# Graph layer and routed experts: graph results cross engines a step later, two groups routed at once, roots on ACT

### Which function is being tuned?

```python
# graph layer, on layernorm(x)
h = einsum('bnf,fu->bnu', xn, W_msg)
msg_sum = einsum('bij,biu->bju', adj, h)
deg = sum(adj, axis=1)
messages = where(deg > 0, msg_sum / maximum(deg, 1.0), 0.0)
x = x + relu(xn @ W_upd + messages + bias)
# routed feed-forward, on the 8192 tokens; the router sees x before its layernorm
probs = softmax(x @ Wr + br); top_p, top_idx = top_k(probs, 2)
weights = top_p / top_p.sum()
xe = layernorm(x) * ln_g[e] + ln_b[e]
y[e] = gelu(xe @ W1[e] + b1[e]) @ W2[e] + b2[e]
out = x + weights[0] * y[top_idx[0]] + weights[1] * y[top_idx[1]]
```

### Which lines change?

The number of steps grows by three. The second normalization, the logits and the low half of a group move to the step behind its residual. Experts and places are found for two groups (16 graphs) at once, three and four steps behind; scatters follow from the fourth step on. ACT takes a square root of all three lines of variances at the end of its step, and DVE makes the inverse of it, with one Newton step, at the start of the next. POOL computes e to the gap's power, which was an Exp on ACT. The residual is written over UH instead of to T. W1 and W2 are loaded from SP's queue behind the first X and ADJ. The W1 products are split over two steps, and so are the largest values; the all-reduce comes a step later and the scales one more. X has 4 slots instead of 3, SR 6 instead of 4. Three PSUM banks become one tile, so that the degrees are read in one instruction.

```diff
+PAIR = 2
+BG = PAIR * G
+BATCHES = STEPS // PAIR
...
-            for j in range(-2, STEPS + 2):
+            for j in range(-3, STEPS + 4):
                 step(j)
         def group(n):
             return 0 <= n < STEPS
+        def batch(j, behind):
+            b = (j - behind) // PAIR
+            return b if (j - behind) % PAIR == 0 and 0 <= b < BATCHES else None
...
+        def lines(j):
+            return slice(0 if group(j) else 2, 3 if group(j + 3) else 2)
+        def steps_before(j, some):
+            return sum(some(i) for i in range(-3, j))
+        def has_roots(j):
+            return group(j) or group(j + 3)
...
+            for n in range(2):
+                load_x(n)
+                load_adj(n)
+            for n in range(2, SLOTS_X):
+                load_x(n)
+            sp.dma_start(w1f[:], W1.rearrange("e d h -> d e h")).then_inc(w1_in, 16)
+            for e in range(2):
+                sp.dma_start(w2f[:, e * 4:(e + 1) * 4], W2[e * 4:(e + 1) * 4].rearrange("e (c p) d -> p e c d", p=P))\
+                    .then_inc(w2_in, 16)
+            for n in range(2, SLOTS_X):
+                load_adj(n)
+            for n in range(SLOTS_X, STEPS):
+                load_x(n)
+                load_adj(n)
...
+            def scatter(n):
+                b = n // PAIR
+                pool.wait_ge(pos_ready, b + 1)
+                for g in range(G):
+                    k = n % PAIR * G + g
+                    pool.indirect_dma_start(rows[:, :], bass.IndirectOffsetOnAxis(ap=pos[:, b % 2, k:k + 1], axis=0),
+                                            SR[:, n % SLOTS_SR, g, :], None).then_inc(scattered[n % SLOTS_SR], 16)
+            def tokens_of(n):
+                if n >= SLOTS_SR:
+                    landed(pool, n - SLOTS_SR)
+                pool.iota(SR[:, n % SLOTS_SR, :, TOK].bitcast(I32), pattern=[[P, G]], base=n * G * P,
+                          channel_multiplier=1).then_inc(tok_ready, 1)
+            def back(n):
+                pool.wait_ge(r2_ready, 2 * (n + 1))
+                if n >= 1:
+                    pool.wait_ge(back_ready, 2 * n)
+                pool.tensor_tensor(vr2[:], ve[:, n % 2, 1], r3[:, n % 2, 1], ALU.mult).then_inc(back_ready, 1)
+                pool.wait_ge(back_ready, 2 * n + 1)
+                if n >= 4:
+                    pool.wait_ge(lg_used, 2 * ((n - 4) // PAIR + 1))
+                pool.tensor_tensor(back2[:, n % 4], vr2[:], r3[:, n % 2, 0], ALU.mult).then_inc(back_ready, 1)
             def step(j):
                 if group(j):
...
+                    tokens_of(j)
+                if group(j - 1):
+                    back(j - 1)
+                if j == 2:
                     pool.wait_ge(amax_in, 1)
                     pool.partition_all_reduce(amax_all[:], amax[:], P, RMAX).then_inc(amax_out, 1)
+                if group(j - 4):
+                    scatter(j - 4)
+                b = batch(j, 3)
+                if b is not None:
+                    pool.wait_ge(gap_ready, b + 1)
+                    pool.tensor_tensor(rt[:, 7], euler[:], rt[:, 6], ALU.pow).then_inc(ex_ready, 1)
...
+            def keep_upd_and_msg(m, k):
+                act.wait_ge(uh_done, 4 * m + k + 1)
+                if m >= 1:
+                    act.wait_ge(x2_ready, 2 * m)
+                nc.scalar.activation(UH[:, 2 * k:2 * k + 2, 0:2 * D],
+                                     bank[UH_BANK[k]].rearrange("p (g d) -> p g d", g=2), ACT.Copy)\
+                    .then_inc(uh_ready, 1)
+            def normalize_again(n, g):
+                if g == 0:
+                    act.wait_ge(r2_ready, 2 * (n + 1))
+                    if n >= 1:
+                        act.wait_ge(xt_done, 2 * n)
+                        act.wait_ge(xlow_ready, n)
+                nc.scalar.activation(XT[:, g], SR[:, n % SLOTS_SR, g, RES:RES + D], ACT.Identity,
+                                     bias=nm[:, n % 2, 1, g:g + 1], scale=r3[:, n % 2, 1, g:g + 1]).then_inc(xt_ready, 1)
             def step(j):
                 m = j + 1
                 if group(m):
                     for h in range(2):
                         act.wait_ge(xnt_done, 2 * m + h + 1)
...
+                        nc.scalar.activation(XNT[:, h], bank[h], ACT.Copy).then_inc(xnt_ready, 1)
+                for k in range(4):
+                    if group(m):
+                        keep_upd_and_msg(m, k)
+                    if group(j - 1):
+                        normalize_again(j - 1, 2 * k)
+                        normalize_again(j - 1, 2 * k + 1)
+                if group(j - 1):
+                    act.wait_ge(xt_ready, G * j)
+                    nc.scalar.activation(halves(SR[:, (j - 1) % SLOTS_SR])[0][:, :, 0:P - 1], XT[:, :, 0:P - 1],
+                                         ACT.Copy).then_inc(xhigh_ready, 1)
                 if group(j + 2):
                     n = j + 2
                     act.wait_ge(adj_in[n % 2], 16 * (n // 2 + 1))
                     if n >= 2:
                         act.wait_ge(msg_done, 3 * (n - 1))
                     nc.scalar.activation(AF[:, n % 2], ADJ[:, n % 2], ACT.Copy).then_inc(adj_f32, 1)
...
                     act.wait_ge(r1_ready, 2 * (n + 1))
                     if n >= 2:
                         act.wait_ge(xnt_done, 2 * (n - 1))
                     for g in range(G):
...
+                        nc.scalar.activation(XN[:, n % 2, g], X[:, n % SLOTS_X, g], ACT.Identity,
+                                             bias=nm[:, (n + 1) % 2, 0, g:g + 1],
+                                             scale=r3[:, (n + 1) % 2, 2, g:g + 1]).then_inc(xn_ready, 1)
+                if group(j - 1):
+                    for h in range(2):
+                        act.wait_ge(xt_done, 2 * (j - 1) + h + 1)
+                        nc.scalar.activation(XTT[:, h], bank[h], ACT.Copy).then_inc(xtt_ready, 1)
+                if -1 <= j <= 0:
+                    for e in range((j + 1) * 4, (j + 2) * 4):
+                        act.wait_ge(w1_product, e + 1)
+                        nc.scalar.activation(w1f[:, e], bank[(RK, LG)[e % 2]], ACT.Copy).then_inc(w1_kept, 1)
+                if 4 <= j < 4 + C:
+                    c = j - 4
+                    act.wait_ge(scales_ready, 1)
+                    nc.scalar.activation(w1h[c], w1f[:, :, c * P:(c + 1) * P], ACT.Copy, scale=sc[:, 3:4])\
+                        .then_inc(high_ready, 1)
+                    nc.scalar.activation(w2h[c], w2f[:, :, c], ACT.Copy, scale=sc[:, 4:5])\
+                        .then_inc(high_ready, 1)
+                if has_roots(j):
+                    if group(j):
+                        act.wait_ge(ve2_ready, 2 * (j + 1))
+                    if group(j + 3):
+                        act.wait_ge(ve1_ready, j + 4)
+                    if group(j - 1):
+                        act.wait_ge(r2_ready, 2 * j)
+                    if group(j + 2):
+                        act.wait_ge(r1_ready, 2 * (j + 3))
+                    nc.scalar.activation(root[:, lines(j)], ve[:, j % 2, lines(j)], ACT.Sqrt).then_inc(root_ready, 1)
...
             def step(j):
...
+                b = batch(j, 4)
+                if b is not None:
+                    ranks(b)
+                if b == BATCHES - 1:
                     totals()
...
+                if group(j + 1):
+                    messages(j + 1)
+                if j == -2:
+                    small_columns()
+                if -1 <= j <= 0:
+                    w1_products(range((j + 1) * 4, (j + 2) * 4))
                 if group(j - 1):
                     logits(j - 1)
...
+            def inverse_roots(i):
+                at, of = lines(i), ve[:, i % 2, lines(i)]
+                v.wait_ge(root_ready, steps_before(i + 1, has_roots))
+                if group(i - 2):
+                    v.wait_ge(back_ready, 2 * (i - 1))
+                if group(i + 1):
+                    v.wait_ge(xn_ready, G * (i + 2))
+                y, t, u = (inv[:, k, at] for k in range(3))
+                m = done(nc.vector.reciprocal(y, root[:, at]))
+                done.wait(m)
+                m = done(tt(t, y, y, ALU.mult))
+                done.wait(m)
+                m = done(stt(u, t, -0.5, of, ALU.mult, ALU.mult))
+                done.wait(m)
+                last = stt(r3[:, i % 2, at], u, 1.5, y, ALU.add, ALU.mult)
+                if group(i):
+                    last.then_inc(r2_ready, 1)
+                else:
+                    last.then_inc(r1_ready, 1)
+                if group(i) and group(i + 3):
+                    v.wait_ge(r2_ready, 2 * i + 1)
+                    stt(nm[:, i % 2, 1], mv2[:, :, 0], -1.0, r3[:, i % 2, 1], ALU.mult, ALU.mult).then_inc(r2_ready, 1)
+                    stt(nm[:, i % 2, 0], mv1[:, :, 0], -1.0, r3[:, i % 2, 2], ALU.mult, ALU.mult).then_inc(r1_ready, 2)
+                elif group(i):
+                    v.wait_ge(r2_ready, 2 * i + 1)
```

(151 more changed lines are left out.)

298 lines of the change are left out of this document (88 added, 210 removed).

### What did one profiled run look like?

How to read it: one execution, slowest core, us unless ns; L and a number is a source line. 1 busy time by engine, 2 the same in 40 slices (tenths; PEclk the granted TensorE clock), 3 DMA queues, 4 the chain that set the end, 5 groups by cost and what they waited for, 6 DMA issues and landing times.

```text
span 483.3 us, 13472 instructions
## 1 busy us (share of the span) xinstructions
PE 362.9 (75%) x4392; PEld 312.0 (65%) x4393; DVE 310.8 (64%) x1062; ACT 271.2 (56%) x376; POOL 262.5 (54%) x292
## 2 busy tenths in 40 slices
PE   0289987648789792410489999999999999999771
PEld 0155265437666662410488989989898989899761
DVE  3726066999498688998166666657666656766621
ACT  1463378466878862410176676666676767677530
POOL 3604004058878877878036555656565666647534
PEclk9999959765885976555599999999999999999987
DMA  9923012035142112263445455545453443444201
GB/s 241 324 59 89 0 35 53 1 98 166 58 143 80 50 51 78 80 217 119 132 117 168 153 167 159 168 151 164 153 149 111 117 132 112 122 121 130 65 23 30
DMA packets 50070, 55.43 MB, mean 115 GB/s; under 512 B 6579, under 2 KB 42837, under 8 KB 50032
## 3 DMA queue, kind: packets, MB, share of 16 engines
q1 hardware_dynamic: 37664, 28.13, 21.9%
q0 software_dynamic: 8608, 21.51, 12.4%
q10 hardware_dynamic: 3760, 5.32, 3.5%
HBM read 31.42 MB, written 24.60 MB: 116 GB/s over the span
## 4 chain that ended last, share of the span: by engine, by line
PE 56%; POOL 12%; ACT 9%; issue 9%; DVE 8%; ACTq 3%; DMA 1%; SPq 0%; POOLq 0%; DVEq 0%
PE zz L744 8%; POOL rows L424 7%; PE zz L746 6%; PE zz L745 6%; PE bank L760 6%; PE bank L762 6%; PE bank L761 6%; PE zz L630 5%; PE bank L718 3%; ACT XN L556 3%; ACT XT L537 3%; ACTq L496 2%; PE bank L610 2%; DVE T L968 2%; PE bank L609 2%
## 5 line engine op out<-in xcount | busy, mean ns | idle before, releaser
L568 ACT ACTIVATE zz<-zz,sc 128x1024 f32<-128x1024 f32 x69 | 75.1, 1088 | 106.6 <-PE zz L746 105.5
L744 PE MATMUL zz<-XN,w1h 128*128 128x128 f16 x552 | 101.1, 223 | 11.2 <-DVE XN L1204 5.7
L457 POOL DMA_INDIRECT rows<-SR x70 | 68.9, 984 | 64.0 <-DVE SR L1199 52.6
L745 PE MATMUL zz<-XN,w1h 128*128 128x128 f16 x552 | 100.8, 222 | 0.0
L746 PE MATMUL zz<-XN,w1l 128*128 128x128 f16 x552 | 100.7, 222 | 0.0
L760 PE MATMUL bank<-w2h,w1f 128*128 x552 | 99.8, 219 | 0.0
L761 PE MATMUL bank<-w2l,w1f 128*128 x552 | 99.7, 219 | 0.0
L762 PE MATMUL bank<-w2h,ADJ 128*128 x552 | 99.7, 219 | 0.0
L1191 DVE SCALAR_TENSOR_TENSOR ADJ<-zz,sc,w1f 128x1024 f16<-128x1024 f32 x69 | 88.1, 1277 | 12.9 <-ACT w1f L574 12.8
L465 POOL DMA_INDIRECT out_rows<-SR x68 | 66.8, 982 | 50.3 <-DVE SR L1199 38.5
L1199 DVE SCALAR_TENSOR_TENSOR SR<-bank,SR 128x128 f32<-128x128 f32 x138 | 42.0, 346 | 72.5 <-PE bank L762 69.3
(11 more groups left out here) (206 smaller groups left out, 670.1 us busy)
## 6 DMA issues: line engine op xcount, KB each, us to landing
SR<-rows SPq DMA_DIRECT2D x138, 132.0 KB, 2.1
X<-in_x SPq DMA_DIRECT2D x8, 512.0 KB, 4.0
ADJ<-in_adj SPq DMA_DIRECT2D x8, 512.0 KB, 5.5
w1f<-in_L_ffn_W ACTq DMA_DIRECT2D x1, 2048.0 KB, 13.0
rows<-SR POOLq DMA_INDIRECT x70, 2.8
out_rows<-SR POOLq DMA_INDIRECT x68, 2.6
rows<-padrow SPq DMA_DIRECT2D x8, 132.0 KB, 2.8
rows<-SR,pos POOLq DMA_INDIRECT x64, 2.4
```

The source lines that it names most:

```text
L457: pool.indirect_dma_start(rows[:, :], bass.IndirectOffsetOnAxis(ap=R[:, q, POSB:POSB + 1].bitcast(I32), axis=0), R[:, q, :], None, bounds_ ...
L568: nc.scalar.activation(zz[u % 2][:], zz[u % 2][:], ACT.Gelu, scale=sc[:, 2:3]).then_inc(g_ready, 1)
L744: mm(z, wh, xt[:, u % DEEP, 2 * k], start=True, stop=False)
L745: mm(z, wh, xt[:, u % DEEP, 2 * k + 1], start=False, stop=False)
```

### How long did it take before?

| | |
|---|---|
| time, median of 3 runs | 489.56 us (485.23 to 491.42) |
| the profiled execution | 485.12 us, its span 483.3 us |
| busy in the span | PE 362.9, DVE 310.8, ACT 271.2, POOL 262.5 us |
| the same from 235 to 483 us (experts) | PE 220.5, DVE 148.3, ACT 151.9, POOL 135.7 us |
| from 200 to 235 us | PE 5.9, DVE 26.4, ACT 1.8, POOL 23.6 us |
| granted PE clock, share of full | 0.59 to 0.83 from 60 to 180 us, 0.97 from 235 us |

### What was expected?

The graph stage was taken as bound by a ring of hand-overs, no engine full: last residual at 168 us plus a 62 us tail gives 230, against 231 before, with the expert stage untouched. Forecast 488 us, range 470 to 502.

### Faster or slower?

Run time went up by 14.2%.

The kernel after takes 558.5 us (median of 4 runs, 553.77 to 561.28); before it took 490.49 us beside it. The ratio is 1.1417, with a 95% interval of 1.1276 to 1.1558. The prediction was 488 us, with 502 as its upper end.

What follows compares the result with a forecast made beforehand.

Steps and rivals of the forecast that it cites:

- the expert stage behind it is not touched: Expert stage, after the graph stage and its tail (first 231 of 483 us): taken as unchanged by the diff.
- The start: Front of the graph stage: about 10 us saved on ACT and about 12 on DVE.
- the issue of the weights' load on ACT: Start of the graph stage: it held ACT for 10.8 us; removing it saves about 10.
- the wait of DVE for the all-reduce: Start of the graph stage: DVE stood 12.7 us for POOL's all-reduce; removing this saves about 12.
- The ring of steps: Graph stage's steady steps: hand-overs between engines, none full; 12.1 + 0.3 + 5.6 = 18 us a step, no shorter than 17.8.
- the 5 that the prediction's sum added: Graph stage: the + 5 us in 184.8 - 10 - 12 + 5 = 168 us, the last residual's start.
- Three powers fewer a step on POOL: Graph stage steps: POOL loses three powers of 1.67 us each step, which frees POOL but not the ring.
- The last residual: End of the graph stage's steps: should start near 168 us, against 184.8 before.
- The tail: Graph stage after the last residual: 32 scatters, 68 us at most, say 62, against 46 before; the front's gain goes back.
- The strongest slow case, 502 us: Graph stage: ring at 20 us in every step and the full 68 us of tail, ending near 502 us.

### Why was the prediction wrong: the expert stage?

**The main cause.** Nearly the whole loss of 68 us comes from one declaration: 16 weight tensors became slices of one tile. With the tensors apart again and all else as after, the kernel took 489.9 us instead of 558.5. With that declaration alone put into the kernel before, it took 549.2 instead of 488.8. Against separate tensors the page counts 628 instructions more, which is 9 a pair of tiles, and the expert stage is 62.5 us longer. With separate tensors that only had different gaps in front of their weights, the kernel took 556.5 us with exactly the instruction count of the kernel after, so it isn't the sharing that is to blame.

**The step that failed: "the expert stage behind it is not touched".** The prediction took the time of this stage over from before, 249 us. It measured 311.2, and this one term is 62 us of the 70 us by which 488 missed. The code of the stage was indeed unchanged, but its operands weren't, as the text ahead of the prediction said ("apart from where its weights lie"). And in this stage PE sets the end. The profile of before gave a warning. In the expert stage PE was busy for 220.5 of 248 us, and ACT, the next, for 151.9, so that whatever holds up PE's matmuls is paid. The cost of the instructions that place the slices could not be read from the busy columns: register instructions aren't counted as busy, and the matmuls took 223 ns in both. Their lines and counts stand in the trace, though, as PEldq FUSED_REGOPS.

**What such a loss looks like.** The idle time in front of the first product's matmul grew from 11.2 to 51.4 us, ended by "issue", with a gap of 0.3 to 1.0 us in most pairs of tiles. The Trainium skill, Advanced Engine Details and Errata, section Sequencer and Instruction Queues, says that an engine's sequencer reads the instructions in order, puts engine work into a queue and runs control instructions itself. The trace agrees. In the gap of a pair the matmuls issued before go on starting every 56 ns until none is left. Then seven register instructions of 74 ns start 133 ns apart, with no matmul among them, and the next matmul starts 0.93 us after the last. In the middle of the second product, where 0.93 us of issued matmuls cover eight such instructions (1.00 us), the gap is only 0.13 us. So they are free for as long as issued matmuls last. The Trainium skill, Perfetto Trace Analysis, section Optimization Strategy, reads a gap that repeats on the engine that should be full as a possible lack of buffers. Here it was not that: the number of buffers was the same when the gap went away.

**The start, predicted about 22 us sooner: right.** Without the issue of the weights' load on ACT, predicted at 10 us, ACT's first normalization starts at 9.1 us instead of 19.4, and the second residual at 55.5 instead of 66.4. Without the wait of DVE for the all-reduce, predicted at 12, the third follows it by 16.9 us instead of 28.9 and starts at 72.5 us instead of 95.3. No run put either back alone.

**The ring of steps, predicted at 18 us a step and no shorter than 17.8: nearly right in size, but it waited elsewhere.** From the third to the last residual five steps took 94.4 us after and 89.5 before, so 18.9 and 17.9 each. These 4.9 us are the 5 that the prediction's sum added without a row for them. Three powers fewer a step on POOL didn't shorten the steps. ACT worked 13.1 us a step, 13.3 predicted. The prediction had it then wait for DVE's inverse roots and residual before it may overwrite UH. The waits from 72 to 167 us (engine and line, waited for: us, times, longest) say otherwise:

```profile
ACT XNT L566 <- PE zz L680: 20.8, 10, 6.0
ACT UH L548 <- DVE SR L1071: 1.9, 1, 1.9
PE zz L723 <- ACT XTT L593: 17.0, 5, 4.2
```

ACT mostly stood for PE's transposes, ahead of XNT, and only once for the residual. PE came late to them because it had itself stood for XTT, late in ACT's step, and had the logits to do first. In the step where the residual did end its wait, root to UH took 5.5 us (130.0 to 135.5), as in the prediction's sum. That the size came near all the same is in part luck.

The last residual was predicted at 168 us and came at 166.9, against 184.8 before. The timeline of DVE in the kernel after (start us, duration us):

```profile
166.89 0.61 DVE L1065 SCALAR_TENSOR_TENSOR UH<-msg,dg,UH 128x128 f32<-128x128 f32 x2
```

**The tail, predicted at 62 us and at most 68: right in its mechanism, too short by 9 us.** Its terms were 19 + 22 + 3 + 2 + 22 = 68 us, from which 6 were taken in case DVE got there sooner. The chain of waits of the kernel after:

```profile
182.16 2.95 POOL rt L498
...
187.76 1.77 POOL rows L465
...
209.55 2.95 POOL rt L498
...
215.13 1.04 POOL rows L465
...
235.22 2.43 DMA rows<-SR,pos
...
240.62 1.94 DMA SR<-rows
```

The last 32 scatters begin at 187.8 us, 20.9 us behind the last residual (19 predicted). They take 21.8 us for the first 16, then a power of 2.95 us and the places up to 215.1, and 22.5 us more until the last has landed at 237.7. That is 70.8 us: each term held within 2 us, and the 6 us taken off did not come. So the graph stage lost all of the 18 us that it had won, and 6.5 more. The prediction's sum had 230 us for this moment against 231 before, so the graph stage alone was forecast within 8 us of 237.7. With the weights apart and one group at a time, scattered a step sooner, this tail shrank by 8 us and the kernel took 482.8 us instead of 489.9, which shows that the pairing and the later step cost time. Up to the load of the first expert tile its tail was still 65.1 us, against 49.3 before, and no run undid these 16 us. By the rows, its last 32 scatters begin 7.9 us behind the residual, and POOL stops three times between groups, for some 3.7 us each. The kernel before was already scattering when its last residual came. It had 27 scatters left, five fewer (6 us), and stopped once, for 6.2 us.

**The strongest slow case, 502 us,** was sought in the ring and the tail alone. It left out the one stage where the cost was. With the tensors apart the kernel took 489.9 us, close to the 488 forecast, though its graph stage was longer than forecast: its tile was loaded at 240.1 us.

### What carries over to other kernels?

Before taking a stage over as untouched, look at what its operands became: where an index is known only at run time, a base offset inside a shared tile can turn one register operation per slice into three. Compare the instruction counts of two pages as well as the busy times. A surplus that no busy column holds, with "issue" in front of the fullest engine, points to address or control work. Here such work cost least where many matmuls were already issued. And when results are taken up later and in bigger batches, the steady steps gain nothing if they are a ring, while the last batch is paid in full in the tail.

### What did the runs show of the hardware?

Register instructions on PE's stream were not free beside matmuls that kept PE busy for 9 tenths. In the expert stage 628 more of them cost 62.5 us, 100 ns each; the kernels' whole times differ by 68.6 us, or by 60.4 where the declaration was put into the kernel before. Within a burst they start 133 ns apart and last 74 ns.

What they cost depends on how many matmuls are issued ahead of them. Eight instructions (1.00 us) behind which 0.93 us of matmuls were still to start left a gap of 0.13 us. Nine (1.13 us) with 0.27 us of matmuls left 0.93 us. As the only extra ones, those that place the W1 slices cost 64 ns each, and those of the W2 slices 99.
